# A core's half of the tokens addressed through a register, the bias and residual additions on VectorE, and W1 mixed ahead of the biases on TensorE

## The chip, the cores and the metric

The kernel runs as one program on the 8 cores of one Trainium2 chip. Each core has five engines that run their own instruction streams and meet only at semaphores: TensorE (PE, with its weight loads shown as PEld), VectorE (DVE), ScalarE (ACT), GpSimd (POOL) and SyncE (SP, which issues most DMAs here). The time is that of the slowest core, in microseconds of device time. Before the change it is 232.87 us, the median of three runs from 232.78 to 232.98.

## The reference

Four images of 224 x 224 pixels become 3136 patches of 4 x 4 pixels each, plus one class token: 3137 tokens of width 128. One layer of attention follows, then one feed-forward network whose weights are mixed per image:

```
h = tokens(x)                                   # (4, 3137, 128)
h = h + attention(layernorm(h))                 # gated delta rule, a recurrence over the tokens
x = layernorm(h)
g = mean over tokens of (relu(x gfc1^T + b) gfc2^T + b)          # 8 numbers per image
W1m = W1 + sum_e g[e] tv_W1[e];  b1m = b1 + g tv_b1              # 512 x 128, and W2m, b2m alike
out = relu(x W1m^T + b1m) W2m^T + b2m
res = x + out
y   = h + (res - mean) / sqrt(var + eps) * lng + lnb             # the last layernorm and residual
```

The mean over the tokens makes the feed-forward part wait for the last token of the attention part.

## The kernel before

Two cores work on one image. The recurrence runs over the tokens in order, so both cores of an image compute the whole attention part, over all 25 chunks of 128 tokens; only the feed-forward part is halved, 13 chunks ("slots") to a core. The input `pick` tells a core which half is its own.

The attention part is a software pipeline of 13 steps of two chunks and seven stages (`turns(body)`): in turn t, the stages work on the steps t, t-1, ..., t-6. The order of the instructions on each engine is that of the code, written out by hand in `body` of each engine's block; there is no scheduler. Turns 0 to 12 take in new steps, turns 13 to 18 only finish. In the last stages a chunk's output is scaled by `oscale` (POOL, a power of -1/2, L639, from DVE's `ovar`, L854), gated by DVE (`og`, L860), transposed on PE (L1290), copied by ACT (`ogT`, L451), and multiplied by Wo (L1296). It gives three kept tensors per chunk, all in `kept`: `h1_kept` (the residual stream), `hn_kept` (its layernorm) and `hnT_kept` (that, transposed).

To give each core its half under the same addresses, the kernel before copies: for each of the seven steps of the second half, ACT writes `picked` = second-half chunk times `pick[1]` (L424), and DVE replaces the first-half chunk by itself times `pick[0]` plus `picked` (`choose_half`, L869). Four of the seven are at the end of turns 12 to 15, right behind `ovar`; the other three come in the feed-forward part.

The feed-forward part starts when DVE has the eight numbers g (`g_all` L1085, `g_T` L1086). PE mixes the biases b1 (L1456) and b2 (L1458) from them, then the second half of W1 (L1461, from `ident_g`, which ACT makes, L585); DVE mixes the first half of W1 and then all of W2 (L1095). Between the two DVE adds b1 (`b1mix`, L1091), for which it waits for PE's b1. Then come four units of four slots (the last has one): `hidden(u)` on PE (L1475, four products of up to 512 columns), relu on ACT (L600), `output(u)` on PE (L1487), and on DVE `res` = out + `fhnb` (L1120), statistics, `centred` (L1134) and, one unit later, `y` (`finish(u)`, L1109), which SP writes out. POOL computes `fhnb` = `hn_kept` + b2 (`biased(u)`, L725), the shift of `h1_kept` by lnb in place (`shift_h1(u)`, L731) and the scale `frs` (L744), in the order of its own code.

At the very start, SP issues the DMA of the embedding weights (L387), waits for a clear of `cbs`, then issues the tap weights, `bo_rows` (L391), which the first residual needs, and more; `pick_cols` comes after the input parts (L396). PE transposes the centred embedding weights (L1152) and folds them into the projections.

Of the kernel before, what the change touches and what calls it, by code (L numbers as in the profile page):

```python
# [29 lines left out]
D = 128  # L30
# [62 lines left out]
def vit_tower(nc, x, pick, embed, projections, biases, taps_kvq, norm_w, WoT, bo, gfc1_wT, gfc1_b, gfc2_wT, gfc2_b,  # L93
              W1, b1, W2, b2, ln_g, ln_b, tv_W1, tv_b1, tv_W2, tv_b2, tv_ln_g, tv_ln_b, out):
    ctx = ExitStack()
    with ctx:
# [31 lines left out]
        pick_cols = sb("pick_cols", [D, 2])  # L128
# [25 lines left out]
        picked = sb("picked", [D, 3, G, C])  # L154
# [86 lines left out]
        hid = [sbs(FB, "hid", [D, UNIT * C]), [t[:, :, :].rearrange("p b c -> p (b c)")[:, 0:UNIT * C] for t in kvg[0:FB]]]  # L241
        fhnb = sbs(2, "fhnb", [D, UNIT, D])
# [58 lines left out]
        def at(b, w=C):  # L301
# [10 lines left out]
            hnT_ps hnT_ready gf_ps relu_ready slot_scaled slot_picked  # L312
# [12 lines left out]
         hn_ready, hnT_ps, hnT_ready, gf_ps, relu_ready, slot_scaled, slot_picked, fw_in, merge_set, ln_ps, ln_ready, gh_ready, g_ps, g_ready,  # L325
# [48 lines left out]
        def picked_by(u):  # L374

            return -(-(unit_slots(u)[-1] + 1) // G)

# [6 lines left out]
        def _(sp):  # L384
            sp.wait_ge(We_zero, 1)
            for dst, src in embedding:
                sp.dma_start(dst, src).then_inc(we_in, 16)  # L387
            sp.wait_ge(We_zero, 2)
# [7 lines left out]
            sp.dma_start(pick_cols[:, :], pick[:, :]).then_inc(pick_in, 16)  # L396
# [13 lines left out]
        def _(act):  # L410
# [6 lines left out]

            def scale_second_half(m):

                n, k, done = chunks(m), m * G, m - SECOND // G  # L420
                if done == 0:
                    act.wait_ge(pick_in, 16)
                need(act, slot_picked, done)
                nc.scalar.activation(picked[:, :, 0:n, :], kept[:, :, k:k + n, :], ACT.Copy, scale=pick_cols[:, 1:2]).then_inc(slot_scaled, 1)  # L424
# [167 lines left out]
            for u in range(UNITS):  # L592
                w = len(unit_slots(u)) * C
                for k in range(FB):
# [3 lines left out]
                    if u < 2 and k == HALF_FB:  # L598
                        scale_second_half(STEPS - 3 + u)
                    nc.scalar.activation(hid[u % 2][k][:, 0:w], bank[(0, 1, 4, 5)[k]][:, 0:w], ACT.Relu, bias=b1mix[:, k:k + 1]).then_inc(hid_ready, 1)  # L600
                if u == 1:
                    scale_second_half(STEPS - 1)

        @block.gpsimd
        def _(pool):
# [115 lines left out]
            def biased(u):  # L721
                n = len(unit_slots(u))
                pool.wait_ge(slot_picked, picked_by(u))
                need(pool, res_ready, u - 1)
                nc.gpsimd.tensor_tensor(fhnb[u % 2][:, 0:n, :], hn_kept[:, UNIT * u:UNIT * u + n, :],  # L725
                                        b2mix[:, :].unsqueeze(1).broadcast_to([D, n, D]), ALU.add).then_inc(fhnb_ready, 1)
# [837 lines left out]
```

## Time and profile before

| what | before |
|---|---|
| median of 3 runs | 232.87 us |
| the profiled execution | 233.06 us |
| its span on the slowest core (core 2) | 231.4 us |
| spans of the 8 cores | 228.5 to 231.4 us |
| busy PE / DVE / ACT / POOL, of that span | 92% / 81% / 60% / 45% |
| attention part, until g is known | to 191.75 us |
| feed-forward part, until the last y | 191.75 to 228.60 us |

The span runs from the first to the last instruction of a core; the profiled execution's own time is 1.66 us longer than the span of its slowest core. All times of single instructions below count from the start of that span. Busy PE is not PE at its peak: the granted clock, given as a share of 2.4 GHz in the tables by stretch, tells how fast it ran while busy.

### The profile page before, as it was taken

What the parts mean: (1) busy time and instruction counts of PE and PEld (TensorE: products, weight loads), DVE (VectorE), ACT (ScalarE), POOL (GpSimd) and SP (SyncE); (2) the same over time, 40 slices, a digit from 0 to 9 for tenths busy, and PEclk for the clock granted to TensorE, in tenths of its full rate; (3) what the DMA queues carried; (4) which work ended last, traced back from release to release, by engine and by line L of the source; (5) the groups of instructions that cost most, each with busy time, mean ns of one, the idle gap of its engine ahead of it and who ended that gap; (6) DMA issues with size and microseconds to landing.
All of it is one profiled execution on the core that took longest, in us unless ns stands there. A gap on an engine that the chain in (4) does not pass through costs nothing.

```text
span 231.4 us, 9457 instructions; the slowest of 8 cores (228.5 to 231.4 us)
## 1 busy us (share of the span) xinstructions
PE 211.8 (92%) x3325; PEld 180.8 (78%) x3325; DVE 187.8 (81%) x834; ACT 138.7 (60%) x568; POOL 103.8 (45%) x256
## 2 busy tenths in 40 slices
PE   8749999999999999999999999999988899999940
PEld 7536877989998999898989898977766688566940
DVE  7374778787989898989898998999988438976995
ACT  2014765858687868787777778877667244475010
POOL 4803344353645455554637263636445313302453
PEclk9758999999999999999999999999999887989996
DMA  4145895000000000000000000000000000000111
GB/s 115 46 123 125 238 274 181 4 3 3 4 4 3 0 7 1 8 0 6 0 8 3 0 4 4 4 4 3 3 4 1 0 0 3 0 0 1 48 45 57
DMA packets 9948, 7.75 MB, mean 33 GB/s; under 512 B 1419, under 2 KB 8511, under 8 KB 9902
## 3 DMA queue, kind: packets, MB, share of 16 engines
q1 hardware_dynamic: 9648, 6.78, 10.9%
q8 instruction: 27, 0.44, 0.8%
q10 hardware_dynamic: 254, 0.37, 0.5%
q14 instruction: 19, 0.16, 0.2%
HBM read 6.30 MB, written 0.85 MB: 31 GB/s over the span
## 4 chain that ended last, share of the span: by engine, by line
PE 71%; POOL 9%; issue 7%; DVE 5%; DMA 4%; SPq 1%; ACT 1%; POOLq 0%; DVEq 0%; ACTq 0%
PE bank L1256 5%; PE bank L1257 5%; PE bank L1475 5%; PE bank L1209 4%; DMA bo_rows<-in_L_attn_bo_dram 4%; PE bank L1186 4%; PE bank L1487 3%; PE bank L1370 3%; POOL oscale L639 2%; PE bank L1345 2%; PE bank L1346 2%; PE bank L1461 2%; PE bank L1304 2%; PE bank L1305 2%; PE bank L1296 2%
## 5 line engine op out<-in xcount | busy, mean ns | idle before, releaser
L639 POOL TENSOR_TENSOR oscale<-ovar,half_neg 128x2 f32<-128x2 f32 (+1 forms) x13 | 11.8, 904 | 34.4 <-DVE ovar L854 34.4
L1209 PE MATMUL bank<-Xd,newblk 32*32 32x32 f32 x800 | 16.5, 195 | 0.8 <-DVE newblk L837 0.6
L1186 PE MATMUL bank<-Yd,Bm 32*32 32x32 f32 x800 | 16.3, 194 | 0.0
L1256 PE MATMUL bank<-SA,xs 128*128 128x256 f32 x50 | 15.6, 396 | 0.0
L676 POOL TENSOR_TENSOR expo<-euler,logit 128x4 f32<-128x4 f32 x13 | 13.2, 1019 | 4.8 <-ACT logit L491 4.6
L1257 PE MATMUL bank<-SB,xs 128*128 128x256 f32 x50 | 15.3, 389 | 0.0
L1209 PEld LDWEIGHTS bank<-Xd,newblk 32*32 32x32 f32 x800 | 11.1, 106 | 5.4 <-DVE newblk L837 1.5
L1186 PEld LDWEIGHTS bank<-Yd,Bm 32*32 32x32 f32 x800 | 11.1, 105 | 4.3 <-DVE Yd L848 0.9
L848 DVE STREAM_TRANSPOSE Yd<-Xd 128x64 f32<-128x64 f32 (+1 forms) x52 | 12.6, 243 | 1.8
L706 POOL COPY Y<-Yd 32x64 f32<-32x64 f32 (+1 forms) x26 | 5.9, 228 | 17.0 <-DVE Yd L848 16.4
L715 POOL COPY X<-Xd 32x64 f32<-32x64 f32 (+1 forms) x52 | 11.9, 228 | 2.4
L883 DVE SCALAR_TENSOR_TENSOR state<-state,gsl,bank 128x128 f32<-128x128 f32 x25 | 8.5, 339 | 5.3 <-PE bank L1242 5.2
L837 DVE TENSOR_TENSOR newblk<-bank,masks 128x64 f32<-128x64 f32 (+1 forms) x52 | 10.9, 210 | 1.5 <-PE bank L1186 1.0
L1475 PE MATMUL bank<-kept,w1T 128*128 128x512 f32 (+1 forms) x32 | 11.9, 522 | 0.0
L474 ACT COPY xs<-xs 51x259 f32<-51x259 f32 (+1 forms) x13 | 5.2, 398 | 11.1 <-DVE xs L967 11.0
L846 DVE TENSOR_TENSOR Xd<-bank,Xd 128x64 f32<-128x64 f32 (+1 forms) x52 | 11.0, 212 | 0.4 <-PE bank L1209 0.2
L451 ACT COPY ogT<-bank 128x256 f32<-128x256 f32 (+1 forms) x13 | 4.7, 364 | 10.9 <-PE bank L1290 10.9
L1257 PEld LDWEIGHTS bank<-SB,xs 128*128 128x128 f32 x50 | 9.8, 197 | 1.5
L562 ACT ACTIVATE relu_h<-bank,gfc_bc 128x128 f32<-128x128 f32 (+1 forms) x25 | 8.9, 361 | 3.4 <-PE bank L1442 3.4
L518 ACT ACTIVATE vt<-kvg,vshift,knorm 128x128 f32<-128x128 f32 x25 | 10.8, 478 | 0.0
L1222 PE MATMUL bank<-state,kT 128*128 128x128 f32 x50 | 10.3, 289 | 0.1
L1070 DVE TENSOR_TENSOR_SCAN decay<-bank,ident 128x128 f32<-128x128 f32 x25 | 9.1, 405 | 1.5 <-PE bank L1392 1.2
(230 smaller groups left out, 757.4 us busy)
## 6 DMA issues: line engine op xcount, KB each, us to landing
tv<-in_L_ffn_tv_W_dram SPq DMA_DIRECT2D x16, 256.0 KB
out_dram<-y SPq DMA_DIRECT2D x3, 256.0 KB, 2.3
xt<-in_x_dram SPq DMA_DIRECT2D x1, 331.5 KB
rhs_all<-in_projections_dram ACTq DMA_DIRECT2D x1, 257.0 KB
w1nat<-in_L_ffn_W_dram SPq DMA_DIRECT2D x1, 256.0 KB
w2nat<-in_L_ffn_W_dram SPq DMA_DIRECT2D x1, 256.0 KB
xt<-in_x_dram SPq DMA_DIRECT2D x1, 204.0 KB
cwA<-in_taps_dram SPq DMA_DIRECT2D x2, 96.0 KB
```

Of the source, the lines that this page charges most:

```text
L518: ins = nc.scalar.activation(vt[jj % 2][:, b, :], kvg[jj % 5][:, b, D:2 * D], ACT.Identity, bias=vshift[:, b:b + 1], scale=knorm[jj % 3][: ...
L639: nc.gpsimd.tensor_tensor(oscale[:, 0:n], ovar[:, 0:n], half_neg[:, 0:n], ALU.pow).then_inc(oscale_ready, 1)
L676: nc.gpsimd.tensor_tensor(expo[:, :], euler[:, :], logit[:, :], ALU.pow).then_inc(expo_ready, 1)
L715: ins = nc.gpsimd.tensor_copy(X[jj % 2][sub(r), 0:n, sub(r)], Xd[jj % 3][sub(r), 0:n, :])
L837: nc.vector.tensor_tensor(newblk[k][:, 0:n, :], split(blk, n, SUB), masks32[:, MASKED.index(k), :].unsqueeze(1).broadcast_to([D, n, SUB]), ...
L846: nc.vector.tensor_tensor(Xd[s % 3][:, 0:n, :], split(level_ps(k)[1], n, SUB), Xd[s % 3][:, 0:n, :], ALU.add).then_inc(X_of, 1)
L848: nc.vector.transpose(flat(Yd[s % 3][:, 0:n, :]), flat(Xd[s % 3][:, 0:n, :])).then_inc(Y_of, 1)
L1186: ins = mm(blk[sub(r), b], Bm[s % 3][sub(r), b, sub(r)], Yd[s % 3][sub(r), b, :], start=True, stop=True)
L1209: ins = mm(xps[sub(r), b], newblk[k][sub(r), b, :], Xd[s % 3][sub(r), b, :], start=True, stop=True)
L1256: mm(t, xs[f % 2][:, now:now + C], SA[:, 0:256], start=True, stop=False)
L1257: return mm(t, xs[f % 2][:, before:before + C], SB[:, 0:256], start=False, stop=True)
L1475: mm(bank[(0, 1, 4, 5)[k]][:, 0:w], w1T[:, k, :], flat(hnT_kept[:, slots[0]:slots[-1] + 1, :]), start=True, stop=True).then_inc(hid_ps, 1)
```

## The change

A core's first slot (0 or 12) is held as an integer, and every use of the kept tensors in the feed-forward part adds it to the address. SP fetches one row of `pick` right behind the embedding weights, ACT multiplies its second element by 12 and writes the integer, and PE (ahead of the transpose of the embedding weights) and DVE (ahead of the first residual) each load it into a register. `scale_second_half` on ACT and `choose_half` on DVE go. `biased` and `shift_h1` move from POOL to DVE, and the shifted residual goes to a tile of its own (`h1_lnb`, over the space of `rhs_all` and `SA`, which the attention part needed) and no longer in place. On PE, the second half of W1 is mixed ahead of the two biases.

```diff
@@ sync
             for dst, src in embedding:
                 sp.dma_start(dst, src).then_inc(we_in, 16)
+            sp.dma_start(pick_row[:, :], pick[0:1, :]).then_inc(pick_in, 16)
             sp.wait_ge(We_zero, 2)
...
-            sp.dma_start(pick_cols[:, :], pick[:, :]).then_inc(pick_in, 16)
@@ scalar
-            def scale_second_half(m):
-                n, k, done = chunks(m), m * G, m - SECOND // G
...
-                nc.scalar.activation(picked[:, :, 0:n, :], kept[:, :, k:k + n, :], ACT.Copy, scale=pick_cols[:, 1:2]).then_inc(slot_scaled, 1)
+            act.wait_ge(pick_in, 16)
+            nc.scalar.activation(first_slot[:, :], pick_row[:, 1:2], ACT.Copy, scale=float(SECOND)).then_inc(slot_known, 1)
...
-                if on(m) and SECOND <= m * G < LATE:
-                    scale_second_half(m)
@@ gpsimd
-            def biased(u):
...
-            def shift_h1(u):
...
             for u in range(UNITS):
                 n = len(unit_slots(u))
                 pool.wait_ge(fmv_ready, u + 1)
+                need(pool, frs_ready, u)
...
-                pool.wait_ge(frs_ready, u + 1)
-                if u + 2 < UNITS:
-                    biased(u + 2)
-                if u + 1 < UNITS:
-                    shift_h1(u + 1)
@@ vector
+                dve.wait_ge(slot_known, 1)
+                first.append(dve.value_load(first_slot[0:1, 0:1], min_val=0, max_val=SECOND))
...
-            def choose_half(m):
-                n, k, done = chunks(m), m * G, m - SECOND // G
-                here = kept[:, :, k - SECOND:k - SECOND + n, :]
-                dve.wait_ge(slot_scaled, done + 1)
-                nc.vector.scalar_tensor_tensor(here, here, pick_cols[:, 0:1], picked[:, :, 0:n, :], ALU.mult, ALU.add).then_inc(slot_picked, 1)
...
-                if on(m) and SECOND <= m * G < LATE:
-                    choose_half(m)
...
-            for m in range(LATE // G, STEPS):
-                choose_half(m)
+            def biased(u):
+                n = len(unit_slots(u))
+                if u == 0:
+                    dve.wait_ge(b2_ready, 1)
+                need(dve, res_ready, u - 1)
+                nc.vector.tensor_tensor(fhnb[u % 2][:, 0:n, :], hn_kept[:, bass.ds(first[0] + UNIT * u, n), :],
+                                        b2mix[:, :].unsqueeze(1).broadcast_to([D, n, D]), ALU.add).then_inc(fhnb_ready, 1)
+            def shift_h1(u):
...
+                nc.vector.tensor_tensor(h1_lnb[u % 2][:, 0:n, :], h1_kept[:, bass.ds(first[0] + UNIT * u, n), :],
+                                        lnb.unsqueeze(1).broadcast_to([D, n, D]), ALU.add).then_inc(h1_shifted, 1)
+            biased(0)
+            shift_h1(0)
+            biased(1)
...
                 ins.then_inc(centred_ready, 1)
+                if u + 2 < UNITS:
+                    biased(u + 2)
+                if u + 1 < UNITS:
+                    shift_h1(u + 1)
@@ tensor
             def transpose_weights():
+                pe.wait_ge(slot_known, 1)
+                first.append(pe.value_load(first_slot[0:1, 0:1], min_val=0, max_val=SECOND))
...
             keep_busy(BUSY[3])
+            for e in range(NE):
+                pe.wait_ge(ident_g_ready, e + 1)
+                ins = mm(half1, ident_g[:, e, :], flat(tv1[:, e, HALF_FB:FB, :]), start=False, stop=(e == NE - 1))
+            ins.then_inc(w1_ps, 1)
             pe.wait_ge(g_ready, 1)
             for k in range(FB):
                 ins = mm(bank[3][:, k:k + 1], tvb1[:, k * D:(k + 1) * D], g_T[0:NE, :], start=True, stop=True)
...
-            for e in range(NE):
-                pe.wait_ge(ident_g_ready, e + 1)
-                ins = mm(half1, ident_g[:, e, :], flat(tv1[:, e, HALF_FB:FB, :]), start=False, stop=(e == NE - 1))
-            ins.then_inc(w1_ps, 1)
...
-                pe.wait_ge(slot_picked, picked_by(u))
...
-                    mm(bank[(0, 1, 4, 5)[k]][:, 0:w], w1T[:, k, :], flat(hnT_kept[:, slots[0]:slots[-1] + 1, :]), start=True, stop=True).then_inc(hid_ps, 1)
+                    mm(bank[(0, 1, 4, 5)[k]][:, 0:w], w1T[:, k, :], flat(hnT_kept[:, bass.ds(first[0] + slots[0], len(slots)), :]), start=True, stop=True).then_inc(hid_ps, 1)
```

Where the instructions stand. First DVE at the end of turn 15, the last of the four places with a copy inside the pipeline; before:

```order
L1054 TENSOR_SCALAR kept<-kept,mv,rstd 128x128
L877 SCALAR_TENSOR_TENSOR Rn<-bank,gsl,vt 128x128 [waits gsl_ready,z_ps,vt_ready,km_ps]
L854 SCALAR_TENSOR_TENSOR ovar<-so,qn2e 128x2 [waits oscale_ready,so2_ready]
L869 SCALAR_TENSOR_TENSOR kept<-kept,pick_cols,picked 128x3x256 [waits slot_scaled]
L860 SCALAR_TENSOR_TENSOR og<-o,oscale,kvg 128x128 [waits ogT_ps,oscale_ready]
L860 SCALAR_TENSOR_TENSOR og<-o,oscale,kvg 128x128
```

and the same place now:

```order
L1015 TENSOR_SCALAR kept<-kept,mv,rstd 128x128
L838 SCALAR_TENSOR_TENSOR Rn<-bank,gsl,vt 128x128 [waits gsl_ready,z_ps,vt_ready,km_ps]
L822 SCALAR_TENSOR_TENSOR ovar<-so,qn2e 128x2 [waits oscale_ready,so2_ready]
L828 SCALAR_TENSOR_TENSOR og<-o,oscale,kvg 128x128 [waits ogT_ps,oscale_ready]
L828 SCALAR_TENSOR_TENSOR og<-o,oscale,kvg 128x128
```

Only the copy into `kept` between `ovar` and `og` is gone; line numbers shift. Next PE at the start of the feed-forward part, from the last fillers (L1265, products of the identity that nobody reads) on; before:

```order
L1265 MATMUL bank<-ident 128x128 [waits gsl_ready]
L1265 MATMUL bank<-ident 128x128
L1456 MATMUL bank<-g_T,few_rows 128x1 [waits g_ready]
L1456 MATMUL bank<-g_T,few_rows 128x1 x3
L1458 MATMUL bank<-few_rows,g_T 128x128
L1461 MATMUL bank<-tv,ident_g 128x256 [waits ident_g_ready] x8
L1475 MATMUL bank<-kept,w1T 128x512 [waits mix_step,slot_picked,ln_ready]
L1475 MATMUL bank<-kept,w1T 128x512
L1475 MATMUL bank<-kept,w1T 128x512 [waits w1_kept]
```

and now:

```order
L1249 MATMUL bank<-ident 128x128 [waits gsl_ready]
L1249 MATMUL bank<-ident 128x128
L1440 MATMUL bank<-tv,ident_g 128x256 [waits ident_g_ready] x8
L1444 MATMUL bank<-g_T,few_rows 128x1 [waits g_ready]
L1444 MATMUL bank<-g_T,few_rows 128x1 x3
L1446 MATMUL bank<-few_rows,g_T 128x128
L1458 ISA [waits mix_step,ln_ready]
L1458 MATMUL bank<-kept,w1T 128x512 x2
L1458 MATMUL bank<-kept,w1T 128x512 [waits w1_kept]
```

The eight W1 products stand ahead of the two biases, and one instruction that computes the address (ISA) stands ahead of each unit's first product. Last DVE around `centred` of unit 1 (the second of four); before:

```order
L1134 SCALAR_TENSOR_TENSOR centred<-res,fmv,lng_lnb 128x128 [waits ln_ready,fmv_ready]
L1134 SCALAR_TENSOR_TENSOR centred<-res,fmv,lng_lnb 128x128 x3
L1109 SCALAR_TENSOR_TENSOR y<-centred,frs,kept 128x128 [waits h1_shifted,frs_ready,centred_ready]
L1109 SCALAR_TENSOR_TENSOR y<-centred,frs,kept 128x128 x3
L1120 TENSOR_TENSOR res<-bank,fhnb 128x512 [waits centred_ready,fhnb_ready,out_ps]
```

and now:

```order
L1110 SCALAR_TENSOR_TENSOR centred<-res,fmv,lng_lnb 128x128 [waits ln_ready,fmv_ready]
L1110 SCALAR_TENSOR_TENSOR centred<-res,fmv,lng_lnb 128x128 x3
L1062 ISA [waits res_ready]
L1062 TENSOR_TENSOR fhnb<-kept,b2mix 128x128
L1070 ISA [waits y_ready]
L1070 TENSOR_TENSOR rhs_all<-kept,lng_lnb 128x512
L1085 SCALAR_TENSOR_TENSOR y<-centred,frs,SA 128x128 [waits h1_shifted,frs_ready,centred_ready]
L1085 SCALAR_TENSOR_TENSOR y<-centred,frs,SA 128x128 x3
L1096 TENSOR_TENSOR res<-bank,fhnb 128x512 [waits centred_ready,fhnb_ready,out_ps]
```

Between `centred` and `y` stand the two additions that were POOL's, each with its address instruction (`rhs_all` and `SA` are the names of the space that `h1_lnb` takes).

## Rows read from the trace of the kernel before

**Rows 1.** The chain that ended last: shares of the span by engine.

```profile
PE 71%; POOL 9%; issue 7%; DVE 5%; DMA 4%; SPq 1%; ACT 1%; POOLq 0%; DVEq 0%; ACTq 0%
```

**Rows 2.** DVE by time, turn 15: start, us, engine, line, operation.

```profile
178.49 1.01 DVE L869 SCALAR_TENSOR_TENSOR kept<-kept,pick_cols,picked 128x768 f32<-128x768 f32 x1
```

**Rows 3.** POOL by time, `oscale` in turn 15.

```profile
178.65 1.41 POOL L639 TENSOR_TENSOR oscale<-ovar,half_neg 128x2 f32<-128x2 f32 x1 [1.17 <-DVE ovar L854]
```

**Rows 4.** POOL by line before turn 12: busy us, mean ns, idle before.

```profile
L639 POOL TENSOR_TENSOR oscale<-ovar,half_neg 128x2 f32<-128x2 f32 x8 | 5.6, 697 | 24.5 <-DVE ovar L854 24.5
```

**Rows 5.** The tile `oscale`, turns 12 to 15: who waited behind it (us, times).

```profile
  PE bank L1290: 1.6, 4
```

**Rows 6.** PE by time, start of the feed-forward part, core 2.

```profile
192.00 1.05 PE L1456 MATMUL bank<-g_T,few_rows 8*128 8x1 f32 x8
...
193.31 5.38 PE L1461 MATMUL bank<-tv,ident_g 128*128 128x256 f32 x16
198.53 1.02 PE L1475 MATMUL bank<-kept,w1T 128*128 128x512 f32 x2
```

**Rows 7.** By stretch, core 2: us, busy PE PEld DVE ACT POOL, granted clock, DMA, GB/s.

```profile
192.00:193.00 1.00, 1.00 (x10) 1.00 (x9) 0.93 (x3) 1.00 (x5) 0.00 (x0) 1.00 0.00 0
195.00:196.00 1.00, 1.00 (x3) 0.76 (x3) 1.00 (x1) 0.00 (x0) 1.00 (x2) 0.50 0.00 0
```

**Rows 8.** PE by time, the W1 products on core 1.

```profile
192.23 3.72 PE L1461 MATMUL bank<-tv,ident_g 128*128 128x256 f32 x16
```

**Rows 9.** ACT and DVE by time, the mix, core 2.

```profile
191.78 2.44 ACT L585 ACTIVATE ident_g<-ident,g_all 128x128 f32<-128x128 f32 x8 [0.93 <-DVE g_T L1086]
191.78 0.48 DVE L1095 SCALAR_TENSOR_TENSOR w1T<-tv,g_all,w1nat 128x256 f32<-128x256 f32 x1
192.30 5.38 DVE L1095 SCALAR_TENSOR_TENSOR w1T<-tv,g_all,w1T 128x256 f32<-128x256 f32 x7
```

**Rows 10.** DVE by time, units 1 to 3.

```profile
217.03 0.69 DVE L1120 TENSOR_TENSOR res<-bank,fhnb 128x512 f32<-128x512 f32 x1 [0.15 <-PE bank L1487]
...
220.67 2.40 DVE L1109 SCALAR_TENSOR_TENSOR y<-centred,frs,kept 128x128 f32<-128x128 f32 x4 [0.45 <-DVE centred L1134]
222.99 0.68 DVE L1120 TENSOR_TENSOR res<-bank,fhnb 128x512 f32<-128x512 f32 x1
...
225.02 1.14 DVE L1134 SCALAR_TENSOR_TENSOR centred<-res,fmv,lng_lnb 128x128 f32<-128x128 f32 x4
...
227.21 1.39 DVE L1109 SCALAR_TENSOR_TENSOR y<-centred,frs,kept 128x128 f32<-128x128 f32 x5
```

**Rows 11.** POOL by time, beside units 1 and 2.

```profile
221.07 1.32 POOL L731 TENSOR_TENSOR kept<-kept,lng_lnb 128x512 f32<-128x512 f32 x1
...
225.51 1.01 POOL L744 TENSOR_TENSOR frs<-fve,half_neg 128x4 f32<-128x4 f32 x1
```

**Rows 12.** DVE by time, additions of two tensors in SBUF, at the start.

```profile
13.95 0.42 DVE L797 TENSOR_TENSOR SA<-cbs,SA 128x256 f32<-128x256 f32 x1
...
14.68 0.28 DVE L801 TENSOR_TENSOR SA<-cbs,SA 128x128 f32<-128x128 f32 x1
```

**Rows 13.** The chain that ended last: its last piece on DVE's sequencer.

```profile
228.34 0.26 DVEq L96
```

**Rows 14.** SP's queue by time, the first issues.

```profile
1.09 0.42 SPq L387 DMA_DIRECT2D We<-in_embed_dram  x1
1.76 1.16 SPq L390 DMA_DIRECT2D cwA<-in_taps_dram  x2
```

**Rows 15.** The tile `pick_cols`: its DMA, from issue to landing.

```profile
DMA to landing us min/median/max: 15.3/15.3/15.3
```

**Rows 16.** PE and ACT by time, at the start.

```profile
7.22 0.30 PE L1152 MATMUL bank<-ident,Wc 128*128 128x128 f32 x1 [1.53 <-DVE Wc L783]
2.40 1.28 ACT L416 ACT_TABLE_LOAD   x1 [2.40 <-issue]
```

**Rows 17.** The tile `bo_rows`: who waited behind it (us, times).

```profile
  PE bank L1338: 1.3, 1
```

More of the change, by code:

```diff
@@ L127, in vit_tower @@
         euler = sb("euler", [D, 2 * G])
-        pick_cols = sb("pick_cols", [D, 2])
+        pick_row = sb("pick_row", [1, 2])
+        first_slot = ctx.enter_context(nc.sbuf_tensor("first_slot", [1, 1], mybir.dt.int32))
         We = sb("We", [D, D])
@@ L153, in vit_tower @@
         h1_kept, hn_kept, hnT_kept = (kept[:, i] for i in range(3))
-        picked = sb("picked", [D, 3, G, C])
         gate_sums = sb("gate_sums", [D, CHUNKS])
@@ L241, in vit_tower @@
         hid = [sbs(FB, "hid", [D, UNIT * C]), [t[:, :, :].rearrange("p b c -> p (b c)")[:, 0:UNIT * C] for t in kvg[0:FB]]]
+        h1_lnb = [t[:, 0:UNIT * D].rearrange("p (t d) -> p t d", t=UNIT) for t in (rhs_all, SA)]
         fhnb = sbs(2, "fhnb", [D, UNIT, D])
@@ L311, in vit_tower @@
             so2_ready ovar_ready oscale_ready og_ready ogT_ps ogT_ready wo_ps h1_ready stats2_done mv2_ready var2e_ready rstd2_ready hn_ready
-            hnT_ps hnT_ready gf_ps relu_ready slot_scaled slot_picked
+            hnT_ps hnT_ready gf_ps relu_ready slot_known
             fw_in merge_set ln_ps ln_ready gh_ready g_ps g_ready g_T_set b1_ps b2_ps b1_ready b2_ready ident_g_ready w1_ps w1_kept
@@ L719, in _ @@
             turns(body)
-            def biased(u):
[L722 to L726, printed above, removed]
-            def shift_h1(u):
-                n = len(unit_slots(u))
-                t = h1_kept[:, UNIT * u:UNIT * u + n, :]
-                nc.gpsimd.tensor_tensor(t, t, lnb.unsqueeze(1).broadcast_to([D, n, D]), ALU.add).then_inc(h1_shifted, 1)
-            pool.wait_ge(ln_ready, 1)
-            pool.wait_ge(b2_ready, 1)
-            biased(0)
-            shift_h1(0)
-            biased(1)
             for u in range(UNITS):
@@ L775, in _ @@
             ins.then_inc(xs_ones, 1)
+            first = []
             def center_weights():
@@ L1096, in _ @@
                                                    flat((start if e == 0 else t)[:, blocks, :]), ALU.mult, ALU.add).then_inc(mix_step, 1)
-            for m in range(LATE // G, STEPS):
-                choose_half(m)
+            def biased(u):
[6 more added lines that the diff above has]
+            def shift_h1(u):
+                n = len(unit_slots(u))
+                if u == 0:
+                    dve.wait_ge(ln_ready, 1)
+                need(dve, y_ready, u - 1)
+                nc.vector.tensor_tensor(h1_lnb[u % 2][:, 0:n, :], h1_kept[:, bass.ds(first[0] + UNIT * u, n), :],
[3 more added lines that the diff above has]
+            biased(1)
             def finish(u):
-                slots = unit_slots(u)
+                n = len(unit_slots(u))
                 dve.wait_ge(centred_ready, u + 1)
@@ L1107, in finish @@
                 need(dve, y_out[u % 2], 16 * (u // 2))
-                for t in range(len(slots)):
-                    ins = nc.vector.scalar_tensor_tensor(y[u % 2][:, t, :], centred[u % 2][:, t, :], frs[u % 2][:, t:t + 1], h1_kept[:, slots[t], :],
+                for t in range(n):
+                    ins = nc.vector.scalar_tensor_tensor(y[u % 2][:, t, :], centred[u % 2][:, t, :], frs[u % 2][:, t:t + 1], h1_lnb[u % 2][:, t, :],
                                                          ALU.mult, ALU.add)
@@ L1147, in _ @@
             pe.wait_ge(we_in, 16 * len(embedding))
+            first = []
             def transpose_weights():
+                pe.wait_ge(slot_known, 1)
+                first.append(pe.value_load(first_slot[0:1, 0:1], min_val=0, max_val=SECOND))
                 pe.wait_ge(con, 2)
```

11 lines of the change are left out of this document (1 added, 10 removed).

## The prediction

> **What bounds the kernel now.** I read the chain of waits first: PE holds 71% of it and POOL 9%, far above DVE's 5% [rows 1], although DVE is busy 81% of the span. So a saving on DVE or POOL counts only where PE stands still behind it. Second, the tables by stretch, to find where PE waits or runs slowly near the edited lines: the end of turns 12 to 15, the first 7 us of the feed-forward part, and the tail, where after `res` of unit 1 no large product is left. Third, in each of these places, the instructions in order of time and the waits of one tile. In [rows 2 to 5] the reader is to see a copy on DVE, a POOL instruction beside it that takes twice its usual time, and PE idle behind that. In [rows 6 to 8] the same eight W1 products (16 instructions) cost 5.38 us on one core and 3.72 us on another. In [rows 10, 11] four `y` take 2.40 us where five take 1.39 us, and the slow four lie beside an addition on POOL.
>
> **The copies in the wind-down (turns 12 to 15).** A copy is 1.01 us on DVE [rows 2]. It starts at 178.49, and POOL's `oscale`, started at 178.65, ends at 180.06, 0.56 us behind the copy's end [rows 3]. That `oscale` takes 1.41 us; the eight of the earlier turns took 0.697 us each [rows 4]. DVE's own `og` waits for `oscale`, PE's transpose (L1290) for `og`, and over the four turns PE is idle there for 1.6 us [rows 5]. Without the copy, `oscale` is ready 0.71 us earlier and DVE is free before it. The gain has three bounds: the idle time of PE, 1.6; four times the shortening of `oscale`, 4 x (1.41 - 0.70) = 2.84, if everything behind moves up; and below, half of the idle time, 0.8, if in each turn PE next meets the previous step of the recurrence, which is bound elsewhere. I take -1.6: PE is dense in the rest of a turn, so what PE doesn't wait is what the turn loses, and hardly more. ACT's copies (`picked`) go too; ACT is busy 60%, and no wait of PE's in these rows ends on ACT, so I cost that at nothing. The one thing late next is the fold of the recurrence, which PE itself feeds.
>
> The Trainium skill, "SBUF — State Buffer", section "Who interferes with whom", says that a DVE operation that reads two tensors in SBUF and a GpSimd operation share one pair of ports, that whoever issues first has it for the whole instruction, and that the other stands still. The longer `oscale` behind the copy [rows 2, 3] agrees with it. By this rule the moved additions would hurt as well as help; that is rival D.
>
> **W1 ahead of the biases.** Now: biases from 192.00, W1 from 193.31, `hidden` from 198.53 [rows 6]; so the biases cost 1.31 from start to start and W1 5.22. In 192 to 193 the clock is granted in full, in 195 to 196 half of it [rows 7], the 1.2 GHz level, and W1 lies mostly in that stretch. On core 1 the same products take 3.72 us [rows 8]; less the overlap of the last end with the next start (0.16 on core 2: 193.31 + 5.38 - 198.53) that is 3.56. What PE did just ahead of the fall is the biases, eight products of one column. With W1 first, the large products follow the fillers with no thin ones between, so I take the full clock for them. `ident_g` starts at 191.78 and takes 2.44 for eight, 0.31 each [rows 9]: the first product can start at about 192.15, and the pace of 0.31 is faster than W1's 3.56 / 8 = 0.45. Then 192.15 + 3.56 = 195.71, the biases + 1.31 = 197.02, `hidden` of unit 0 there instead of at 198.53: -1.5. The step also needs DVE's half of W1. Its first product is 0.48, and the other seven, with POOL working beside them for most of the time, 5.38, 0.77 each [rows 9]. POOL's additions there are gone, so I put all eight at 0.52 (0.48 and a little between): done at 191.78 + 8 x 0.52 = 195.9. If they kept 0.77, they would be done at 197.68, 0.7 late, and the gain would be 0.8. `b1mix`, the next on DVE, now waits for the biases at about 196.9, some 1.0 us; behind it are queued the W2 mix and the additions for units 0 and 1. Their reader is `output` of unit 0, which comes a whole `hidden` (over 7 us) after 197.0, and the W2 mix alone waits no longer than now, since today it cannot begin before 197.68 either. The additions, three of some 0.70, take the place of three copies of up to 1.01 [rows 2]: nothing.
>
> **The tail.** `res` of unit 1 at 217.03 is bound by PE (idle 0.15), the last `y` ends at 228.60 (227.21 + 1.39): 11.57 us, nearly all DVE [rows 10]. Five `y` in 1.39 are 0.28 each; those of unit 1 take 2.40, of which 1.3 is the wait for POOL's addition that lasts from 221.07 to 222.39 [rows 10, 11]. New order on DVE: 3.19 to the end of `centred` of unit 1 (220.67 - 0.45 - 217.03), `biased(3)` of 128 columns 0.28, `shift_h1(2)` of 512 columns, four `y` 1.11, then from `res` of unit 2 to the last `y` 227.21 - 222.99 = 4.22 with `shift_h1(3)` of 128 columns 0.28 in it, and 1.39. Additions of two tensors in SBUF took 0.28 at 128 columns and 0.42 at 256 [rows 12]; by that slope 512 columns are 0.70, beside `res` of the same width from PSUM at 0.69 [rows 10]. Sum 3.19 + 0.28 + 0.70 + 1.11 + 4.22 + 0.28 + 1.39 = 11.17. Three address instructions come on top. The trace has none; the bounds are 0 (they are handled while the queue runs ahead) and 0.26, the length of DVE's last piece on its sequencer [rows 13]. I take 0.05 each, near the lower end, since they move no data: 11.32, so -0.25. With 0.26 each it would be 11.95, +0.4. On PE one such instruction stands ahead of each `hidden`, four in all, 0.2 to 1.0 us, of which three are beside DVE's work; I leave them at nothing, with +0.25 in the range.
>
> **The start.** SP's queue: the embedding weights end at 1.51, the next issue starts at 1.76 after the clear of `cbs` [rows 14]. One issue of 0.42 between them pushes the rest by at most 0.26 and at least 0. PE stands for 1.33 us behind `bo_rows` [rows 17], which is among those pushed; I take +0.1. PE's wait for the register is put ahead of L1152, which stands idle for 1.53 already [rows 16]; behind it on PE is all folding of the projections. A load of a register is not in the trace; the nearest row is ACT's table load, 1.28 [rows 16], so 0 to 1.28. If the row of `pick` lands within 4.2 us of its issue, everything fits into the wait that is there. Of the same array `pick_cols` took 15.3 us to land [rows 15], behind all the input parts; the new one is second in its queue. I take nothing here and keep the case as rival E. DVE's load lies in its wait for `bo_rows`.
>
> **Sum.** +0.1 - 1.6 - 1.5 - 0.25 = -3.25. The profiled execution took 233.06, so 229.81; it lay 0.19 above the median of 232.87, so **229.6 us**. One term at its poor end gives 230.4 (wind-down 0.8), 230.3 (W1 at 0.8) or 230.2 (tail +0.4), the start at its best and a little more of the wind-down 229.0; two such misses rarely come together, so the forecast's own range is 228.6 to 230.6.
>
> **Rivals.**
> A, the forecast: 55%.
> B, the slow clock stays. If it comes from something else than the thin products (the waits of PE around g), W1 runs at half, or the biases now stand right ahead of `hidden` and the fall meets that instead. Either costs what it cost before, 5.22 - 3.56 = 1.66: 229.6 + 1.66 = 231.2. For it: the thin products are still there, and `hidden` is just as large. Against: core 1 had them as well and kept its clock [rows 8]. 17%.
> C, the wind-down gives the whole 2.84 because the turns are a chain through `oscale`: 229.6 - 1.24 = 228.4. For it: the same pattern four times; against: PE's own idle time is only 1.6 [rows 5]. 12%.
> D, the shared port turns round: POOL's `frs`, 1.01 us [rows 11], holds off the moved DVE additions, up to 0.35 each in units 1 and 2: +0.7, 230.3. For it: [rows 2, 3]; against: four `centred` at 225.02 beside `frs` at 225.51 took 1.14, 0.285 each, like the undisturbed `y` [rows 10, 11]. 8%. By the skill's section above, `centred`, which takes its second tensor from SBUF too, should have stood still there, and the trace doesn't agree at this point.
> E, slower: the row of `pick` lands late, and PE is held at the transpose. At 15.3 us from its issue at 1.55 [rows 14, 15], with 0.2 for ACT and 1.28 for the load, PE would go on at 18.3, not 7.22: 11.1 late, less the 1.33 that it stands behind `bo_rows` anyway, +9.8: 239.4. It begins to cost at a landing of 5.5 us (7.22 + 1.33 - 1.55 - 1.48) and outweighs the gain from 8.8. For it: [rows 15]; against: queue position, and the weights issued just ahead were folded by 7.22. 5%.
> F, the wind-down gives nothing, because DVE's or the recurrence's next wait takes its place: 231.2. 3%.
>
> **Numbers.** Faster by over 0.2% (0.47 us, about what a measurement can tell from no change): A, C and D whole, B and F nearly, 88%. Within 0.2%: 6%, E with a landing near the turning point, and several small misses at once. Slower: 6%. The range 228.2 to 231.4 takes in B, C, D and F.
>
> **What would show it.** `oscale` of turns 12 to 15 at 0.70 and L1290's idle time behind it gone: the wind-down. W1 at about 3.7 with the clock granted in full, and `hidden` of unit 0 about 5.3 us after g: the second term; W1 near 5.3, or the first `hidden` products stretched: B. `y` of units 0 and 1 at 1.1 for four, and 11.3 from `res` of unit 1 to the last `y`: the third. PE's idle time ahead of the first transpose grown above 1.53: E. The forecast is wrong if PE's idle time in turns 12 to 15 stays with another tile named, or the first `hidden` starts later than 6 us after g.

## The result, and the profile after

The changed kernel took 230.94 us (median of four executions, 228.42 to 231.11), the kernel before beside it 232.93. The ratio of the two is 0.9873, with an interval from 0.9842 to 0.9904; two further series on another chip, against its own executions of before, gave 0.9788 (0.9745 to 0.9832) and 0.9781 (0.9729 to 0.9833). It is faster, and the forecast of 229.6 us lies 1.3 us below the median and 1.2 us above the fastest of the four. Its four executions spread over 2.7 us, those of the kernel before beside it over 1.3 (on the other chip its 23 executions spread over 3.1), and the trace shows where this comes from.

In the profiled execution (231.11 us) the cores stand as follows, each line with the span and the mean granted clock:

```profile
core 0: 229.3 us, clock 0.971
core 1: 229.4 us, clock 0.941
core 2: 226.4 us, clock 0.963
core 3: 225.0 us, clock 0.968
...
core 7: 224.9 us, clock 0.968
```

Cores 4 and 5 have spans like 0 and 1, core 6 like 2. So the same program takes 225 on two cores, 226.5 on two, 229.3 on four, and the slowest core is the time. Where the three groups part, from the starts of single products (before: core 2, the slowest; after: core 1, the slowest, and core 3, among the fastest):

| stretch, us | before, core 2 | after, core 1 | after, core 3 |
|---|---|---|---|
| start to the first transpose of `og` | 59.10 | 59.26 | 57.74 |
| from there to the last one (end of the wind-down) | 125.58 | 124.08 | 124.04 |
| from there to the product with gfc2 | 6.27 | 5.64 | 5.64 |
| from there to `hidden` of unit 0 | 7.58 | 6.25 | 6.25 |
| `hidden` to `output` of unit 0 | 7.12 | 7.51 | 6.97 |
| from there to the end of the last product | 16.85 | 19.32 | 16.26 |
| from there to the end of the last `y` | 6.11 | 4.40 | 5.31 |
| sum, the end of the last `y` | 228.61 | 226.46 | 222.21 |

Core 3 has what the change gives when nothing else happens. Core 1 has the same and loses 1.5 us at the start, as cores 0 and 2 of the kernel before did, and about 2.7 us in the feed-forward part: its granted clock is 0.81 there. The rows by stretch (columns as in [rows 7]) of core 1 and then of core 3:

```profile
198.00:201.00 3.00, 3.00 (x8) 1.30 (x7) 2.86 (x5) 2.21 (x4) 0.00 (x0) 0.92 0.00 0
204.00:207.00 3.00, 3.00 (x24) 3.00 (x24) 0.00 (x0) 0.00 (x0) 0.00 (x0) 0.81 0.00 0
213.00:216.00 3.00, 3.00 (x24) 3.00 (x24) 0.32 (x1) 0.00 (x0) 0.00 (x0) 0.81 0.30 93
...
204.00:207.00 3.00, 3.00 (x11) 1.55 (x10) 2.48 (x12) 1.38 (x3) 0.40 (x2) 1.00 0.00 0
213.00:216.00 3.00, 3.00 (x28) 2.96 (x27) 2.93 (x14) 0.78 (x4) 1.36 (x2) 1.00 0.00 0
```

The reader is to see PE busy all the time in both, and the third figure from the end: 0.81 against 1.00. From about 200 to the end of its products at 222 core 1 never leaves 0.81. In the kernel before, cores 2 and 3 had such a stretch for some 5 us (204.2 to 209.3 on core 2).

The edited places, first the end of turn 15 on core 1 (POOL, then DVE by time), and who waited for `oscale` in the whole run:

```profile
177.52 0.69 POOL L624 TENSOR_TENSOR oscale<-ovar,half_neg 128x2 f32<-128x2 f32 x1 [1.17 <-DVE ovar L822]
178.25 0.61 DVE L828 SCALAR_TENSOR_TENSOR og<-o,oscale,kvg 128x128 f32<-128x128 f32 x2 [0.81 <-POOL oscale L624]
...
  PE bank L1274: 0.4, 1
```

`oscale` is back at 0.69 [rows 3: 1.41], and the four waits of PE behind it in turns 12 to 15 [rows 5] are gone from this list; the 0.4 is a fifth one, of the last transpose at 183.34, which stood in the kernel before as well. But two of the four go on under another name. PE by time, the transposes of `og` in turns 14 and 15 on core 1:

```profile
172.35 0.41 PE L1274 MATMUL bank<-ident,og 128*128 128x128 f32 x2 [0.16 <-ACT relu_h L551]
179.64 0.41 PE L1274 MATMUL bank<-ident,og 128*128 128x128 f32 x2 [0.55 <-ACT relu_h L551]
```

In turn 15 DVE's `og` is done at 178.86 (178.25 + 0.61), and PE stands until 179.64 for ACT's `relu_h`, the relu of the gate that the same transposes wait for. Next PE by time from W1 on, core 1 and then core 3:

```profile
190.27 3.72 PE L1440 MATMUL bank<-tv,ident_g 128*128 128x256 f32 x16 [0.16 <-ACT ident_g L574]
193.92 1.05 PE L1444 MATMUL bank<-g_T,few_rows 8*128 8x1 f32 x8
195.23 7.68 PE L1458 MATMUL bank<-kept,w1T 128*128 x16
202.74 4.44 PE L1470 MATMUL bank<-w2T,hid 128*128 128x128 f32 x32
...
193.67 7.13 PE L1458 MATMUL bank<-kept,w1T 128*128 x16
200.64 3.73 PE L1470 MATMUL bank<-w2T,hid 128*128 128x128 f32 x32
```

W1 takes 3.72 on every core, as it did before only on cores whose clock had stayed up [rows 6, 8]. `output` of unit 0 is 4.44 against 3.73: that is the 0.81. Last the tail on DVE, core 3:

```profile
211.42 0.69 DVE L1096 TENSOR_TENSOR res<-bank,fhnb 128x512 f32<-128x512 f32 x1 [1.57 <-PE bank L1470]
...
214.53 0.28 DVE L1062 TENSOR_TENSOR fhnb<-kept,b2mix 128x128 f32<-128x128 f32 x1
214.73 0.69 DVE L1070 TENSOR_TENSOR rhs_all<-kept,lng_lnb 128x512 f32<-128x512 f32 x1
215.33 1.14 DVE L1085 SCALAR_TENSOR_TENSOR y<-centred,frs,SA 128x128 f32<-128x128 f32 x4
216.38 0.68 DVE L1096 TENSOR_TENSOR res<-bank,fhnb 128x512 f32<-128x512 f32 x1
...
221.86 0.35 DVE L1085 SCALAR_TENSOR_TENSOR y<-centred,frs,SA 128x128 f32<-128x128 f32 x1
```

From `res` of unit 1 to the last `y` 10.79 us (221.86 + 0.35 - 211.42) in place of 11.57, four `y` in 1.14 in place of 2.40 [rows 10].

### The profile page after: what moved, and what is told of

It reads as the page before. It is cut to its first block, busy times and chain, and to the rows that moved or that the text cites. A ratio compares the mean times of both kernels' runs of the same rounds, so it can differ in the third digit from the quotient of the medians.

```text
span 229.3 us, 9456 instructions; the slowest of 8 cores (224.9 to 229.4 us)
## 1 busy us (share of the span) xinstructions
PE 213.3 (93%) x3325; PEld 181.8 (79%) x3325; DVE 180.4 (79%) x835; ACT 134.2 (59%) x562; POOL 92.3 (40%) x248
## 4 chain that ended last, share of the span: by engine, by line
PE 74%; issue 8%; DVE 7%; POOL 7%; ACT 1%; POOLq 0%; DVEq 0%; ACTq 0%
PE bank L1458 5%; PE bank L1240 5%; PE bank L1241 5%; PE bank L1193 4%; PE bank L1470 4%; PE bank L1170 4%; PE bank L1354 3%; PE bank L1329 2%; PE bank L1330 2%; PE bank L1322 2%; PE bank L1426 2%; PE bank L1288 2%; PE bank L1289 2%; PE bank L1280 2%; PE bank L1220 2%
## 5 line engine op out<-in xcount | busy, mean ns | idle before, releaser
L624 POOL TENSOR_TENSOR oscale<-ovar,half_neg 128x2 f32<-128x2 f32 (+1 forms) x13 | 8.9, 687 | 35.0 <-DVE ovar L822 35.0
L710 POOL TENSOR_SCALAR fve<-fmv 128x4 f32<-128x4 f32 (+1 forms) x4 | 1.4, 352 | 34.9 <-DVE fmv L1104 34.9
L1458 PE MATMUL bank<-kept,w1T 128*128 x32 | 13.2, 566 | 0.0
```

The source lines that it names most:

```text
L1458: mm(bank[(0, 1, 4, 5)[k]][:, 0:w], w1T[:, k, :], flat(hnT_kept[:, bass.ds(first[0] + slots[0], len(slots)), :]), start=True, stop=True).t ...
```

## The experiments

**The changed kernel again**, to see how often 0.81 comes:

> The changed kernel once more, for the spread over its executions. Theory 1 (a pair of cores of one image falls to a granted clock of 0.81 from the middle of the first hidden on, 2.8 us, when both run the feed-forward part at the same moment): core spans fall into groups near 225.0, 226.5 and 229.2, the third always in pairs (0,1), (2,3), (4,5), (6,7) whose partners are within 0.3 us of each other; executions near 230.9 with such a pair, near 228.4 without. Rival (the 0.81 stretch is a chance of single cores): cores at 229.2 whose partner stands at 225 to 227.

228.83 (228.36 to 230.85, six executions). One execution had the pair (6,7) at 229.0 and 228.9 and took 230.85; the other five had no core above 227.2. Over the two series this pattern is in 4 of 10 executions, five pairs of 40, and in none of the five did the partners differ by more than 0.2 us. As theory 1 expected; what brings it the run does not show.

**Biases first again.** In the changed kernel the loop over W1 goes back behind the biases:

```diff
-            for e in range(NE):
-                pe.wait_ge(ident_g_ready, e + 1)
...
             pe.wait_ge(g_ready, 1)
...
+            for e in range(NE):
+                pe.wait_ge(ident_g_ready, e + 1)
...
```

> The changed kernel with the biases ahead of W1 again, all else kept. The step of the prediction says that this costs 1.3 to 1.5 us in every core (W1 at the 1.2 GHz level again, 5.2 us from start to start in place of 3.56). Theory 1 adds that the low stretch keeps the clock from falling to 0.81 for long: cores at 226.3 to 228.0, none above 228.5, time 228.5 to 229.7, so faster than the changed kernel's usual 230.9. Rival (the 0.81 stretch comes from the copies or the additions that are gone, not from the order on TensorE): pairs at 229.2 + 1.4 = 230.6, time 232.3.

230.64 (229.50 to 232.19), ratio 0.9835 (0.9799 to 0.9871), some 1.8 us above the changed kernel on that chip. PE by time, W1 on core 5 and on core 0:

```profile
190.03 3.72 PE L1445 MATMUL bank<-tv,ident_g 128*128 128x256 f32 x16
...
191.43 5.41 PE L1445 MATMUL bank<-tv,ident_g 128*128 128x256 f32 x16
```

Five of the eight cores had W1 at 5.4 with the clock granted at 0.50, the 1.2 GHz level, right behind the thin bias products; three had the same products ahead of W1 and kept the full clock. From the product with gfc2 to `hidden` it is 7.6 on the five and 5.92 on the three, against 6.25 on every core with W1 first. So the order is worth 1.35 us where the clock would fall, and costs 0.33 where it would not. But cores 6 and 7 were at 0.81 all the same (230.5 and 230.3): the order of W1 and the biases does not decide that, and the part of theory 1 that said so fell.

**W1 first alone**, in the kernel before, the same loop moved the other way:

> The kernel before with W1 ahead of the biases, nothing else. By the prediction's own step alone: 232.9 - 1.5 = 231.4, less if the wait for VectorE's half of W1 (0.8 us late on core 1 before) remains: 232.2. Theory 1: pairs whose partners are in step lose 2.8 us to a clock of 0.81, core spans 230.0 + 2.8 = 232 to 233, time 233.5 to 234.5 in most executions: slower than before. Rival (the 0.81 stretch is due to another part): no core above 231, time 231.4 to 232.2.

233.78, ratio 1.000 (0.9972 to 1.0028): no gain, and not for the reason given, since its trace has no stretch at 0.81 in the feed-forward part of any core. `hidden` starts 6.25 behind gfc2, as the step says. Then, on core 1, DVE, POOL and PE by time:

```profile
198.33 8.19 DVE L1095 SCALAR_TENSOR_TENSOR w2T<-tv,g_all,w2T 128x512 f32<-128x512 f32 x7
...
199.42 1.72 POOL L731 TENSOR_TENSOR kept<-kept,lng_lnb 128x512 f32<-128x512 f32 x1
...
206.57 2.61 PE L1487 MATMUL bank<-w2T,hid 128*128 128x128 f32 x21 [1.75 <-DVE w2T L1095]
```

Seven steps of the W2 mix take 8.19 instead of 5.48, because POOL's three additions, released by the late biases, now lie beside them instead of beside DVE's W1; PE waits 1.75 for W2, and `hidden` to `output` of unit 0 is 8.87 instead of 6.87, on every core. What the order gives ahead of `hidden` (1.35), POOL takes back behind it, and 0.65 more: a core gets slower by that. That the medians are equal all the same goes with the core spans of the kernel before on this chip, up to 234.0; what they lost there no trace shows.

**Additions back on POOL**, in the changed kernel (the two functions and a register load of its own in the gpsimd block, `nc.vector` to `nc.gpsimd`):

> The changed kernel with the bias and residual additions back on GpSimd, behind its own register load; the shifted residual still goes to a tile of its own, copies still gone, W1 first. Prediction's step: the tail from the residual of unit 1 to the last y grows by 0.25; what the two traces show (from the last matrix product to the last y 6.1 us before, 5.3 after) says 0.8. In a core without the 0.81 stretch: 225.0 + 0.8 = 225.8 as the lowest span. Rival (the shared port of VectorE and GpSimd costs nothing, the tail is set elsewhere): no core changes by more than 0.1 us, lowest span 225.0, four y of one unit at 1.1 us. The W2 mix on VectorE has GpSimd's additions beside it now and may lose 1 us, hidden behind the first hidden.

232.95, ratio 0.9965 (0.9928 to 1.0002): 4.1 us above the changed kernel of the same chip, not 0.8. Its tail is 0.7 longer (6.0 from the last product to the last `y`), as expected. On every core 2.0 more is the same wait as in the run before, of which the expectation said that the first `hidden` covers it. DVE and PE on core 1:

```profile
194.43 8.29 DVE L1082 SCALAR_TENSOR_TENSOR w2T<-tv,g_all,w2T 128x512 f32<-128x512 f32 x7
...
202.77 5.46 PE L1474 MATMUL bank<-w2T,hid 128*128 128x128 f32 x32 [1.84 <-DVE w2T L1082]
```

Behind that wait `output` itself takes 5.46 here, and 3.84 on core 2. The third part of the loss is this, and it is the clock; by stretch, core 1 and then core 2:

```profile
204.00:207.00 3.00, 3.00 (x17) 3.00 (x16) 0.00 (x0) 0.00 (x0) 0.00 (x0) 0.50 0.00 0
...
204.00:207.00 3.00, 3.00 (x27) 3.00 (x28) 0.00 (x0) 0.00 (x0) 0.00 (x0) 1.00 0.00 0
```

Five of the eight cores fell to the 1.2 GHz level in `output` of unit 0 and lost 1.6 us so; three did not, and behind the same wait in the run before no core did, so the wait alone does not decide it. W1 first and the additions on DVE thus belong together: the first alone gives nothing, and it pays only because the second takes POOL from beside the W2 mix.

**Additions alone**, in the kernel before, copies and order kept:

> The kernel before with biased and shift_h1 on VectorE (units 0 and 1 ahead of the last three copies), nothing else: copies kept, biases first. Theory (GpSimd's additions cost in the tail and beside the mix): 0.8 us less from the last matrix product to the last y (5.3 in place of 6.1), W1 on VectorE 0.52 us a step; TensorE's W1 is at the 1.2 GHz level in most cores as before, so nothing more: time 0.8 to 1.0 below the kernel before. Rival (moved additions are held off by POOL's pow, or hold up the copies): no change or slower.

232.19, ratio 0.9954 (0.9933 to 0.9974), that is 1.1 us (0.6 to 1.6). From the last product to the last `y` 5.3 on every core, W1 on DVE seven in 3.61 instead of 5.38 [rows 9], TensorE's W1 at 5.4 on seven of eight cores. As expected.

**A copy put back**, in the changed kernel:

```diff
+                if on(m) and SECOND <= m * G < LATE:
...
+                    nc.vector.scalar_tensor_tensor(spare[:, :, :, :], kept[:, :, k:k + G, :], ones[:, 0:1], kept[:, :, k - SECOND:k - SECOND + G, :], ALU.mult, ALU.add)
```

> The changed kernel with one VectorE instruction of the copy's size (128 x 768, two inputs in SBUF, result read by nobody) put back behind ovar in turns 12 to 15. Theory (the copy on VectorE holds POOL's oscale and with it TensorE): from the first to the last transpose of og 125.4 us as before in place of 124.05, oscale 1.41 us each, lowest core span 226.3; and, since TensorE then waits longer there, more cores fall to the 1.2 GHz level right behind the wind-down (7.0 us from the last transpose of og to the product with gfc2 in place of 5.64), as 7 of 8 cores before and 2 of 8 after. Rival (the gain came from ACT's copies or from the waits between the two, not from VectorE's): 124.05 unchanged, lowest core 225.0.

233.43 (230.88 to 233.72), ratio 0.9985 (0.9954 to 1.0016): the whole gain is gone, though not by the copy's own 1.35 us alone. Core 6, DVE, then POOL, then who waited for `oscale`:

```profile
176.25 1.01 DVE L1039 SCALAR_TENSOR_TENSOR spare<-kept,ones 128x768 f32<-128x768 f32 x1
...
176.41 1.41 POOL L625 TENSOR_TENSOR oscale<-ovar,half_neg 128x2 f32<-128x2 f32 x1 [1.17 <-DVE ovar L823]
...
  PE bank L1280: 1.9, 5
```

DVE does not stand idle ahead of the copy, so the wait for `hnT_ready` that goes with it in the code costs nothing. First to last transpose of `og` 125.4 on all eight cores, against 124.0 to 124.4 in the three profiled executions without it: this one instruction, four times, is the term of the wind-down, and ACT's copies are no part of it. Seven of eight cores took 6.5 to 7.0 us from there to gfc2 instead of 5.64. On core 5 this reads, by stretch:

```profile
183.00:186.00 3.00, 2.85 (x14) 2.85 (x15) 1.46 (x6) 0.27 (x1) 1.03 (x3) 0.54 0.00 0
```

The clock is granted at the 1.2 GHz level there, and the fillers that PE issues for this stretch do not keep it up. What W1 first and the tail gave is still there on every core (6.25 from gfc2 to `hidden`, 5.3 for the tail). Eight of the ten executions also had a pair near 230.3 or 231.7 in the list of cores, 14 of 40 pairs, and in the trace cores 4 and 5 are at 0.81; the two executions without such a pair took 230.88 and 231.02, some 2.5 us above the changed kernel's 228.4. Why the pairs come more often than without the copy the runs don't show.

**Filling the start.** Five unread products of ones in TensorE's wait for `Wc` (the centred embedding weights), three in its wait for `xs` a little later:

> The changed kernel with five products of ones (read by nobody) in TensorE's wait for the centred embedding weights, and three in its wait for the gate weights. Theory (half of the cores fall to the 1.2 GHz level already in the first of these waits, the others some 2 us later, and that is the 1.5 us between core spans of 225.0 and 226.5): the first transpose of og at 57.7 or earlier on all cores, 226.5 and 0.99 gone from the lists; time 226.8 to 227.3 without a pair at 0.81 and without a fall behind the wind-down. Rival (the fall comes from the thin products of the folding): first transposes of og as now, 57.7 and 59.2, or all at 59.2 plus up to 0.3 for the products added.

229.11, ratio 0.9819 (0.9793 to 0.9844). What it fills, in the changed kernel on core 3, and then the first folding product (L1140) on core 0, behind the same wait of 1.5 us:

```profile
7.22 0.30 PE L1136 MATMUL bank<-ident,Wc 128*128 128x128 f32 x1 [1.53 <-DVE Wc L749]
7.45 0.69 PE L1140 MATMUL bank<-few_rows 1*128 1x256 f32 x2
...
7.60 1.22 PE L1140 MATMUL bank<-few_rows 1*128 1x256 f32 x2
```

Cores 1 and 5 take 1.22 as well, with the granted clock at 0.50 from 7.3 on; on cores 0 and 6 the record shows no fall, and the length of the products alone tells it. With the fillers, core 2:

```profile
5.48 1.82 PE L1133 MATMUL bank<-ones 128*128 128x128 f32 x10
7.22 0.30 PE L1140 MATMUL bank<-ident,Wc 128*128 128x128 f32 x1
7.45 0.69 PE L1144 MATMUL bank<-few_rows 1*128 1x256 f32 x2
```

The product took 0.69 on all eight cores, here and when the run was made again. The first transpose of `og` came at 55.0 to 58.5 (57.7 to 59.3 without), so every core was earlier than the slower ones without the fillers, and the fastest core took 222.2. But the slowest were at 227.4, two cores at 0.81, and the time is not the 226.8 to 227.3 that was expected without such a pair.

**Filling the end of the wind-down as well:**

> As the run before (x5), and four more unread products in TensorE's waits at the end of the wind-down (two ahead of the transposes of og in turn 15, one ahead of its product with Wo, one ahead of the last transpose). Theory: no core falls to the 1.2 GHz level behind the wind-down, so 5.64 us from the last transpose of og to gfc2 on all cores, or 0.2 to 0.5 more for the products. Then the two cores of each image stand in step in all four pairs; if being in step is what brings 0.81, most executions have such a pair and take 229 to 230; if it is a chance of its own, one execution in three or fewer has one and the median is 226.8 to 227.3.

229.86, ratio 0.9866 (0.9841 to 0.9890): nothing gained over the filled start. The four products cost 0.5 us in the wind-down (124.4 to 124.9), two of eight cores took 7.0 to gfc2 all the same and a third 6.3, and the cores were not brought into step. Two of its pairs were at 0.81, partners 0.7 and 0.3 us apart.

**Beside each other on one chip:** the changed kernel, the filled start, and the filled start with four more unread products among the thin ones of the folding.

> The changed kernel a third time, on the same chip as the two runs beside it: 228.4 to 229 without a pair of cores at 0.81, 230.8 to 231.1 with one, by what its executions showed so far (4 of 10 with one).

> The run x5 again, beside the changed kernel. Its cores started 0.8 to 2.7 us earlier than those of the changed kernel, but the slowest core of an execution carried another loss (0.81, or the fall behind the wind-down). Theory (the slowest core is the one that collects two losses, so taking one of three away from most cores gives little): 0 to 0.8 us below the changed kernel's median on the same chip, 228.2 to 229.1. Rival (being in step less often, fewer pairs at 0.81): 227 or below in more than half of the executions.

> As x5, with one more unread product behind each thin one (one row against 128 or 256 columns) of the folding, four in all, some 1.0 us on TensorE at the full clock. Theory (the thin products are what lets the clock fall there in the cores where x5 did not hold it): first transpose of og at 55.5 to 56.3 on all 8 cores, no 57 or 58; time 227.5 to 228.5 without a pair at 0.81. Rival: the fall stays on some cores, og at 57 to 59 there, 0.5 to 1.0 slower than x5.

228.62 (ratio 0.9781, 0.9729 to 0.9833), 230.78 (0.9851, 0.9797 to 0.9904) and 229.81 (0.9766, 0.9707 to 0.9824). The median of the filled start is 2.2 us above the changed kernel's here, where 0 to 0.8 below was expected; the intervals of the two ratios overlap, so that it is slower is not shown. The third missed its 227.5 to 228.5 too and, with its fastest execution at 226.72, cannot be told from the changed kernel. In the third, no core's clock fell in the folding or right behind it (in the two traces of the filled start it did on two and on three cores, at 10.5 to 13.7), so that the thin products let it fall there agrees with the trace. Three cores still had their first `og` at 58.8 to 59.5, but these fell later, at about 34.4, behind a stop of PE of 1.6 to 2.2 us for which the trace names no releaser. In the lists of the filled start single cores stand at 229.7 to 229.9 whose partners are at 223.8 to 225.9, and in that of the changed kernel one at 231.2 whose partner is at 226.3. If these are 0.81 too (no profiled execution has one), partners needn't be in step for it. No version here beats the changed kernel for certain.

## Why the prediction came out as it did

- **The wind-down**, forecast -1.6, measured -1.33 (125.38 on core 0 of before to 124.05) and confirmed by the copy put back. That the copy holds `oscale`, and `oscale` TensorE, was right. The working of its size was not. It took PE's whole idle time ahead of the four transposes as gone, put ACT at nothing, and named the fold of the recurrence as the one thing late next; but 0.7 of that idle time stays (0.16 and 0.55 in turns 14 and 15), behind ACT's `relu_h`. Of the forecast's own signs of being wrong, idle time that stays with another tile named, half came true. And the wind-down lost 1.33, more than the 0.8 of idle time that went, where the prediction said hardly more than that; no run here places the other 0.5. So the size came near by two misses against each other. Rival C (2.84) and F (nothing) are out.
- **W1 ahead of the biases**, forecast -1.5, measured -1.33 to `hidden`, of which 0.1 is lost up to `output` (6.87 to 6.97). The reason was right: the clock falls behind the thin products in five of eight cores with biases first, in none with W1 first (three cores kept it with biases first, so the thin products do not always bring it). But the step counted the W2 mix behind the late biases at nothing and named as cover the time of `hidden`. That cover holds only with POOL's additions gone; with them it costs 2.0 us, as W1 first alone showed, and the prediction did not say that this term hangs on the other edit. Rival B (the slow level stays, or moves on to `hidden`) is out: W1 takes 3.72 on every core, and `hidden` 7.13 for all sixteen on core 3. That the median came near B's 231.2 is another thing, the 0.81 that begins within `hidden` on four cores (7.68 on core 1).
- **The tail**, forecast -0.25, measured -0.78: mis-sized. The sum added whole durations, where each instruction starts some 0.08 before the modelled end of the one ahead (`shift_h1` 0.69 long, the next start 0.60 later), and charged 0.05 for each address instruction, which no row of DVE shows as idle time.
- **The start**, forecast +0.1, not told from nothing: the first transpose of `og` at 59.12 on core 0 of before, and on cores whose folding was as slow 59.21 to 59.31 after and 59.07 to 59.21 in the two repeats. The wait for `bo_rows` that the term leaned on [rows 17] was that of one core: core 2 folded faster and then stood 1.33 us for it; in the changed kernel no core of the trace has such a wait of PE's. Rival E is out: the row of `pick` was there by 4.54, as the start of ACT's product shows, and PE's load of 0.48 ended inside the wait for `Wc`:

```profile
4.54 0.20 ACT L415 ACTIVATE first_slot<-pick_row 1x1 int32<-1x1 f32 x1 [0.52 <-DMA pick_row<-in_pick_dram]
...
L1133 PEldq TENSOR_LOAD <-first_slot x1: 483/483/483, 4.8 to 4.8; - x1
```

- **Rival D** (POOL's power holds the moved additions) is out: `biased` and `shift_h1` take 0.28 and 0.69 beside `frs` at 1.01, as alone. By the Trainium skill, "SBUF — State Buffer", section "Who interferes with whom", an operation of DVE with two inputs in SBUF contends with one of GpSimd that reads SBUF. The W2 mix beside POOL's additions (8.19 and 8.29 against 5.48) and `oscale` behind the copy (1.41 against 0.69) agree; `centred` and the additions beside `frs` do not. That the pair is held for the whole instruction, on which this rival leaned, the section says of DVE's two-port modes.
- **What the sum left out.** Two things, both of the clock. The fall behind the wind-down, which [rows 7] did not reach back to, was on seven of eight cores before (6.3 to 7.6 us from the last `og` to gfc2) and on two after (5.64 on the others): some -1.2 on most cores. And 0.81 in the feed-forward part: +2.5 to +2.7 net on the cores that have it. They are of opposite sign, and the forecast landed between the two: an execution without 0.81 is at 228.4, with it at 231.0.
- **Added up**, on a core without either of these: -1.33 in the wind-down, -1.36 to `hidden`, +0.1 to `output` and -0.78 in the tail, -3.4 beside the forecast's -3.25. The direction and the places were right, but the sum is as near as that because the tail gave 0.5 more than forecast and the other two terms less. The median's own gain of 2.0 us is another sum: it takes in the two terms of the clock. 230.94 lies outside the forecast's own range of 228.6 to 230.6 and inside the wide one of 228.2 to 231.4, which was there for rivals that did not come true; that it lies there is luck.

What brings 0.81 stays open. In the profiled executions of all these kernels seven pairs of cores of one image had it for long; both cores had it each time, and their `hidden` of unit 0 started within 0.75 us of each other, each counted from the start of its own core. Of the pairs further apart none had it for long, but cores 2 and 3 of the kernel before, 2.9 us apart, had it for 5 us; most pairs in step did not have it either, and the lists quoted above speak against being in step as a condition. The Trainium skill, "TensorE: Matmul & The Clock Gate", section "Seeing it yourself", knows this level (13/16) as a limit on current that takes a whole die once a third core on it runs dense products. The level agrees with 0.81; the extent does not: in the profiled execution after, cores 2 and 3 were at 1.00 beside 0 and 1 at 0.81 on the same die, and in both repeats all eight cores ran dense at 1.00.

## What to carry to other kernels

An instruction off the critical engine can cost through what it holds: here 1 us on DVE doubled a tiny POOL instruction on which TensorE waited. Before the whole idle time behind such a wait is booked as a gain, the wait that ends next is to be read: here half of it stayed behind another engine. When two edits move work between engines in the same stretch, price each with the other undone as well: one of these was worth nothing alone. And with eight cores the slowest counts, so a saving on every core shows in full only when the slowest one has not collected losses of the clock as well.

## What the hardware showed that I had not expected

The granted clock stays at 0.81 for over 20 us on two neighbouring cores while others of their die run at 1.00, and costs 2.5 to 2.7 us here. And behind the wait of 1.53 us and more for `Wc` at the very start half of the cores of the changed kernel fold at the 1.2 GHz level from the first product on (1.22 against 0.69 us), 1.5 us on the span. With the wait filled none did so, and a core that kept its clock gained up to 2.7 us more.
